# Activation rows turned two pieces ahead in a sorted mixture-of-experts layer, with four smaller moves of order

### Which function is being tuned?

```python
x = x + attn(layernorm(x))
#   q = (h @ Wq + bq) * 8 ** -0.5, k = h @ Wk, v = h @ Wv + bv, 16 heads
#   key allowed if chunk(key) <= chunk(query) (chunks of 100), or key <= query + 50
#   softmax over the allowed keys, @ v, @ Wo + bo
x = x + ffn(layernorm(x))
#   probs = softmax(h @ gate_w.T)            8 experts
#   topk_probs, topk_idx = top_k(probs, 2)
#   y_e = gelu(h @ w1_e.T + b1_e) @ w2_e.T + b2_e      128 -> 512 -> 128
#   out = sum over the two chosen experts of topk_prob * y_e
```

### What does the change do?

- Rows: rows_turn of pieces 0 and 1 both happen in attention's last unit, and step N_STEPS + m turns piece m + 2 instead of piece m + 1. The order of the list on GpSimd, which gathers the rows, stays.
- TensorE's step: the second half of `first` moves behind the last attention values (`values`); only step N_STEPS, pass 0, has any, so these two stand inside piece 0's first layer.
- The first items of the last chain start one step later.
- The loads of the weights of passes 19 and 20 stand after the fifth and the eighth result gather, not both after the eighth.
- The three output stores of the first three query blocks are issued by ScalarE at its end, not by GpSimd between and after its gathers.

```diff
--- before.py
+++ after.py
@@ -135,7 +135,7 @@
                    (_first[NG + 2] + 3, _first[NG + 2] + 4, *(_first[NG + 3] + k for k in (2, 3, 4, 5, 6)))))
         _last = ("choose", "rank")
     else:
-        _when = (N_STEPS + k for k in (1, 2, 3, 4, 5, 6, 7, 7, 8, 9, 10, 10, 11, 11, 12, 13, 14))
+        _when = (N_STEPS + k for k in (2, 3, 4, 5, 6, 7, 7, 8, 8, 9, 10, 10, 11, 11, 12, 13, 14))
         _last = ("gates", "gates_turn", "b2_add")
     for _n, _what in zip(_when, (*NORM_PARTS * ("normalise",), "project", "norm_2", "root_2", "root_2_end", "norm_2x", "x2_turn",
                                  "logits", "route", "shares", "top", *_last)):
@@ -143,6 +143,7 @@
 for _k in range(PLAN_PARTS):
     at_step(FIRST_STEP[-2] + 3 + _k, "plan", _k)
 at_step(FIRST_STEP[-1] + 6, "rows_turn", 0)
+at_step(FIRST_STEP[-1] + 9, "rows_turn", 1)
 at_step(N_STEPS + 11, "x_split", NB - 1)
 for _b in range(NB - 1):
     at_step(N_STEPS + N_SORTED + (6, 8, 9)[_b], "gather", _b)
@@ -151,6 +152,7 @@
     if _t + 2 >= N_SORTED:
         at_step(N_STEPS + _t + 2, "piece_turn", _t)
 LAST_SIDE = max(SIDE)
+LATE_PARTS = {(0, 1, 0): N_PASS - 2, (0, 1, 3): N_PASS - 1}
 
 
 MISC_USERS = ("q_operand", "small_weights", "expert_weights", "project", "x2_turn", "logits", "rank", "gates_turn",
@@ -162,8 +164,8 @@
     for n in range(LAST_SIDE + 1):
         yield from (w for w in SIDE.get(n, ()) if w[0] in MISC_USERS)
         m = n - N_STEPS
-        if 0 < m + 1 < N_SORTED and m >= 0:
-            yield "rows_turn", m + 1
+        if 0 <= m < N_SORTED - 2:
+            yield "rows_turn", m + 2
         if 2 <= m < N_SORTED:
             yield "piece_turn", m - 2
 
@@ -540,12 +542,6 @@
                 else:
                     nc.gpsimd.dma_start(to, w_dram[P * (t - N_SORTED):P * (t - N_SORTED) + P, :]).then_inc(parts_in[t % W_BUFS], 16)
 
-            def send_out(b):
-                pool.wait_ge(out_ready, b + 1)
-                tiles = slice(TB * b, TB * b + TB)
-                nc.gpsimd.dma_start(out.rearrange("a (i p) d -> p (a i) d", p=P)[:, tiles, :], x_sb[:, tiles, :]
-                                    ).then_inc(out_sent, 16)
-
             def load_rows(t):
 
                 pool.wait_ge(misc_filled, MISC_USE["rows_turn", t - 2] if t >= 2 else MISC_USE["q_operand", len(UNITS) - 1])
@@ -588,14 +584,8 @@
                         nc.gpsimd.indirect_dma_start(y_got[:, b, k, i, :], None, y_sorted,
                                                      bass.IndirectOffsetOnAxis(y_index[:, b, k, i:i + 1].bitcast(U32), 0)
                                                      ).then_inc(y_fetched[b], 16)
-                if b == 0:
-                    load_parts(N_PASS - 2)
-                    load_parts(N_PASS - 1)
-                if b == 1:
-                    send_out(0)
-            send_out(1)
-            send_out(2)
-            pool.wait_ge(out_sent, 16 * (NB - 1))
+                        if (b, k, i) in LATE_PARTS:
+                            load_parts(LATE_PARTS[b, k, i])
 
         @block.scalar
         def _(act):
@@ -698,6 +688,13 @@
                         act.wait_ge(ring_drained, s + 1)
                         fs = slice(2 * half, 2 * half + 2)
                         nc.scalar.copy(h_hi[:, m % 2, fs, :], h_sb[:, m % 2, fs, :]).then_inc(h_high, 1)
+
+            for b in range(NB - 1):
+                act.wait_ge(out_ready, b + 1)
+                tiles = slice(TB * b, TB * b + TB)
+                nc.scalar.dma_start(out.rearrange("a (i p) d -> p (a i) d", p=P)[:, tiles, :], x_sb[:, tiles, :]
+                                    ).then_inc(out_sent, 16)
+            act.wait_ge(out_sent, 16 * (NB - 1))
 
         @block.vector
         def _(dve):
@@ -1206,8 +1203,8 @@
                     dve.wait_ge(y_ready, gated)
                 for what, a in sorted(SIDE.get(n, ()), key=lambda w: (w[0] == "o_copy") == (n < N_STEPS)):
                     side(what, a)
-                if 0 <= m < N_SORTED - 1:
-                    split_rows(m + 1)
+                if 0 <= m < N_SORTED - 2:
+                    split_rows(m + 2)
                 if 0 <= m < N_PASS:
                     h_rest(m, 0)
 
@@ -1460,8 +1457,6 @@
                     first(m, 0)
                 for what, a in SIDE.get(n, ()):
                     side(what, a)
-                if 0 <= m < N_PASS:
-                    first(m, 1)
                 if n == 0:
                     weights(7, EARLY_W)
                 if n < N_STEPS:
@@ -1471,8 +1466,10 @@
                     keep_warm(3)
                 for done in values_at(n):
                     values(done)
-                if 0 <= m < N_SORTED - 1:
-                    side("rows_turn", m + 1)
+                if 0 <= m < N_PASS:
+                    first(m, 1)
+                if 0 <= m < N_SORTED - 2:
+                    side("rows_turn", m + 2)
                 if 0 <= m - EXPERT_LAG < N_PASS:
                     second(m - EXPERT_LAG)
                 if 2 <= m < N_SORTED:
```

### What does the profiler show before the change?

The page is one execution under the profiler, slowest core; times in us unless marked ns, Lnnn a source line. Parts: engine busy times, 40 slices in busy tenths (PEclk is TensorE's granted clock), DMA queues, the critical chain, the costliest instruction groups (busy, mean ns, idle before and its releaser), DMA issues.

```text
span 510.6 us, 8600 instructions
## 1 busy us (share of the span) xinstructions
PE 436.1 (85%) x3223; PEld 212.8 (42%) x3223; DVE 292.8 (57%) x727; ACT 404.7 (79%) x499; POOL 145.7 (29%) x152
## 2 busy tenths in 40 slices
PE   1975889879999999899999999997999998899750
PEld 1875222223222323222122212225788886687630
DVE  6798694676534554522475542115778869556571
ACT  1468879878999989999989999998687788678420
POOL 6111000210060000058891432012233420028760
PEclk9998999999999999999999999999899999999895
DMA  7505911000010200014453021604576775764611
GB/s 196 172 22 182 401 39 20 6 8 12 12 54 1 72 6 7 10 35 156 195 227 115 24 71 51 208 6 129 157 246 217 240 242 198 241 226 124 239 57 41
DMA packets 24729, 59.53 MB, mean 117 GB/s; under 512 B 3512, under 2 KB 11112, under 8 KB 20848
## 3 DMA queue, kind: packets, MB, share of 16 engines
q0 software_dynamic: 6992, 37.75, 21.9%
q1 hardware_dynamic: 14480, 14.67, 9.9%
q10 hardware_dynamic: 3216, 6.55, 3.5%
HBM read 35.88 MB, written 20.99 MB: 111 GB/s over the span
## 4 chain that ended last, share of the span: by engine, by line
PE 32%; ACT 27%; issue 13%; POOL 6%; DVE 5%; DMA 0%; ACTq 0%; DVEq 0%; POOLq 0%
ACT probs L673 25%; PE pv L1415 8%; PE ring L1437 7%; PE pv L1453 6%; POOL y_got L588 6%; PE ring L1398 4%; PE misc L1217 3%; DVE probs L1186 1%; PE misc L1307 1%; PE misc L1316 1%; DMA y_got<-y_sorted,y_index 0%; ACT h_sb L695 0%; DVE h_lo L1175 0%; POOL w_parts L541 0%; ACT h_hi L700 0%
## 5 line engine op out<-in xcount | busy, mean ns | idle before, releaser
L673 ACT ACTIVATE probs<-ring 128x1024 f32<-128x1024 f32 (+10 forms) x316 | 270.4, 1024 | 21.7 <-PE ring L1398 20.9
L1415 PE MATMUL pv<-probs,v_op 128*32 128x512 f32 (+11 forms) x1376 | 158.6, 533 | 9.5 <-DVE probs L1186 8.3
L1398 PE MATMUL ring<-q_op,k_op 64*128 64x512 bf16 (+11 forms) x688 | 107.2, 348 | 13.6 <-ACT probs L673 6.5
L1186 DVE TENSOR_TENSOR probs<-probs,mask 128x400 f32<-128x400 f32 (+11 forms) x76 | 46.2, 629 | 73.3 <-ACT probs L673 73.0
L1398 PEld LDWEIGHTS ring<-q_op,k_op 64*128 64x128 bf16 x688 | 27.0, 93 | 143.4 <-ACT probs L673 123.6
L1175 DVE TENSOR_TENSOR h_lo<-h_sb,h_hi 128x1024 fp32r<-128x1024 f32 x42 | 51.1, 1219 | 17.5 <-ACT h_hi L700 17.5
L513 POOL DMA_INDIRECT x_sorted<-xn,slots x24 | 24.6, 1025 | 123.5 <-DVE slots L1075 117.1
L1453 PE MATMUL pv<-h_hi,w_parts 128*128 128x512 f32 x160 | 53.8, 397 | 0.0
L1415 PEld LDWEIGHTS pv<-probs,v_op 128*32 128x32 f32 x1376 | 27.9, 108 | 53.7 <-issue 38.0
L700 ACT CAST h_hi<-h_sb 128x1024 fp32r<-128x1024 f32 x42 | 44.1, 1050 | 1.3
L695 ACT ACTIVATE h_sb<-ring,b_of 128x512 f32<-128x512 f32 x52 | 32.9, 683 | 14.6 <-PE ring L1437 13.3
(11 more groups left out here) (199 smaller groups left out, 479.9 us busy)
## 6 DMA issues: line engine op xcount, KB each, us to landing
w_dram<-w_out POOLq DMA_DIRECT2D x8, 1024.0 KB, 4.2
w_parts<-w_dram POOLq DMA_DIRECT2D x8, 1024.0 KB, 5.4
x_sorted<-o_sb ACTq DMA_DIRECT2D x1, 6400.0 KB, 22.5
raw<-in_L_ffn_w_dram SPq DMA_DIRECT2D x16, 256.0 KB, 4.4
y_sorted<-y_rows SPq DMA_DIRECT2D x13, 256.0 KB, 5.6
sums<-o_sb SPq DMA_DIRECT2D x128, 16.0 KB
xnT<-gates_dram SPq DMA_DIRECT2D x8, 256.0 KB, 3.6
x_sb<-_attn_hidden_states_dram SPq DMA_DIRECT2D x4, 256.0 KB, 3.6
```

The costliest lines, as they stand in the source:

```text
L673: nc.scalar.activation(to, of, ACT.Exp).then_inc(ring_drained, 1)
L1186: nc.vector.tensor_tensor(p_cols, p_cols, mask[:, kt:kt + 1, m0:m0 + c1 - c0].to_broadcast([P, G, c1 - c0]), ALU.min).then_inc(masked, 1)
L1398: ins = nc.tensor.matmul(to, k_op[rows, 2 * g + c, P * kt:P * kt + P], q_op[rows, u % 2, c, c0:QB], start=True, stop=True, tile_position=( ...
L1415: ins = nc.tensor.matmul(pv[32 * k:32 * k + 32, c0:QB], v_op[:, kt, col:col + 32], probs[:, n % 3, k, c0:QB], start=(kt == 0), stop=(kt == ...
```

### What were the times without the change?

| What | Value |
|---|---|
| Median of 3 runs | 511.92 us |
| Profiled execution, its own time | 512.29 us |
| Its span in the trace | 510.6 us, granted TensorE clock 0.976 |
| TensorE matmuls busy | 436.1 us (85%) |
| ScalarE busy | 404.7 us (79%) |
| VectorE busy | 292.8 us (57%) |
| GpSimd busy | 145.7 us (29%) |
| TensorE busy from 363 to 396 us | 33.00 of 33.00 us, clock 1.00 |
| TensorE busy from 414 to 437 us | 20.24 of 23.00 us, clock 1.00 |
| GpSimd busy from 456 to 476 us | 16.41 of 20.00 us |

### Faster or slower?

New time over old: 1.0964, so slower.

The kernel after took 561.58 us, the median of four runs (558.91 to 563.41), against 511.89 us before, also the median of four: a ratio of 1.0964, with a 95% interval of 1.0903 to 1.1024. It is 9.6% slower, nearly 50 us, above the top of the predicted range.

A forecast was written before the change was run, and what follows sets the result against it. The prediction took TensorE to set the pace in the expert passes, with late gathers of rows now making it wait. 511.9 + 28 of waits - 5 of gains = 535 us, range 519 to 545 us.

The forecast's parts named there:

- the gather of rows would be late: In the passes, rows wanted at 415.93 us land at about 419.4 us, so TensorE stands for 3.5 us.
- the wait would come back in every pass: Next gather waits for the second layer behind the late turn; nine turns, passes 2 to 10, are hit: 31.5 us.
- the gains: Split waits in passes 0 and 1, one beside the last chain's routing, and the store issue go: together about 5 us.
- the wait of a pass: TensorE's wait for late rows at each turn in passes 2 to 10: 3.5 us each.
- the cut: Transfers may get through a little sooner in a longer pass, so 28 us is counted instead of 31.5.
- 0.83 us was for the output stores: The store issue between the result gathers goes, on the chain that sets the end: 0.83 us gained.
- the wait for the split in pass 1: Turning rows two ahead takes the split wait out of passes 0 and 1: 1.76 + 1.82 us gained.
- the earlier load of the weights of pass 19: Loading the weights of pass 19 earlier brings nothing that the prediction can see.
- the last attention values inside piece 0: Placing these values inside piece 0 brings nothing that the prediction can see.
- +28 and -5: Whole kernel: 28 us added by waits for rows in nine passes, about 5 us gained elsewhere.

### Why was the prediction right in direction and half the size?

The main cause of the slowdown: the change turns each piece's rows one pass sooner, but GpSimd still gathers them behind a gather of weights that waits for the second layer. With the rows turned one ahead again the kernel took 501.7 us instead of 561.6, and with two ahead kept and only GpSimd's list changed, so that the rows are asked for ahead of that wait, it took 498.4 us. A pass without side work grew from 6.4 to 13.6 us. Of the 7.2 us, 4.4 us are wait for the rows. Another 2.6 us are there because TensorE's clock was at half after the wait: the turn took 1.09 us, against 0.63 us behind a wait at the full clock, and the second layer 4.93 instead of 2.76 us. The last 0.2 us are the turn's start, which nothing overlaps behind a wait (0.63 instead of 0.44 us in the chain). Nine such passes took 122.5 us instead of 63.1, 59.4 us more. It is less than 9 x 7.2 = 65 us because before they also held side work, which now lies in the shadow of the waits, and the gap of 1.82 us with the slow stretch behind it, which the other moves took out.

Point by point:

- Right: that the gather of rows would be late, that the wait would come back in every pass and not fade, and that it would outweigh the gains. The nine passes from the third on waited 3.5 to 4.7 us each.
- Mis-sized: the wait of a pass. The prediction took 3.5 us, and cut the sum of nine from 31.5 to 28 us because transfers might get through sooner in a longer pass. The trace shows ten waits and 40.1 us, 38.5 of them in the nine passes. The 3.5 us was read at a pass whose turn stood behind 0.81 us of extra matmuls for the routing. That very pass waited 3.60 us, but an ordinary pass wants its rows 0.81 us sooner, which gives 4.3 us. And the cut was not to be had: with the transfers at half of their old load, the gather still took 5.9 us from issue to landing, as before. The tenth wait, 1.6 us in pass 0, was missed: the gather of the third piece's rows stands behind weights that wait for the end of attention.
- Missed outright, and the larger error: the clock. The prediction priced a wait as the time of the wait, and put the work behind it at its old length. The kernel after does that work at 0.50 to 0.54 of the full clock, which costs 9 x 2.6 = 23 us. With the waits filled by idle matmuls the clock stayed at 1.00 and the kernel took 542.0 us instead of 561.6. The Trainium skill, TensorE: Matmul & The Clock Gate, HAM oscillation, tells of a kernel whose waits for transfers between short groups of matmuls put the array's clock at half each time; this trace agrees, with a turn of 1.08 to 1.09 us and a clock of 0.50 in the second layer behind each of the nine waits, and 1.00 throughout a pass once the wait was filled. Behind the wait of 1.6 us, in pass 0, the turn took 0.63 us. The trace of the kernel before had the sign of it: behind its gap of 1.82 us the first layer took 4.30 us instead of some 2.8, at a granted clock of 0.50 from 360.0 to 362.2 us.
- Mis-sized: the gains, taken as 5 us. Of these, 0.83 us was for the output stores leaving GpSimd. That move alone took the kernel before from 513.5 to 503.6 us, 10 us. It wasn't the issue between the gathers: in its place GpSimd's sequencer now stands for 1.22 us in the chain. The gain is at the end of the kernel, where SyncE stood 7.8 us before and 0.2 us with the stores on ScalarE.
- Put down to the wrong move: the wait for the split in pass 1, 1.82 us. It was to go because the rows are turned two ahead, but it was gone with the rows turned one ahead too. By the traces what took it out is a move that the prediction didn't price, the last chain starting one step later: its first item no longer stands ahead of the split on VectorE. That move wasn't tried alone. What turning two ahead itself gains with the list in order isn't shown: 501.7 and 498.4 us are 3 us apart, but their intervals overlap.
- Not contradicted: that the earlier load of the weights of pass 19 and the last attention values inside piece 0 bring nothing. Neither was tried alone. With the rows turned one ahead the change took 501.7 us, and with the stores alone 503.6 us, within their intervals.

The sum as the profiled executions have it: up to 356.1 us the two kernels are level (the wait of 1.6 us in pass 0 stands where the gap of 1.76 us was), the nine passes add 59.4 us, and the rest is 11.8 us shorter, 8.2 of them at the end. 510.6 + 59.4 - 11.8 = 558.2 us, the span of the kernel after. The prediction had +28 and -5 in their place.

### What carries over to other kernels?

When work is moved ahead, look at the in-order list of the engine that fetches its data: a fetch that stands behind a wait for the very stage that now needs it closes a loop, and its whole latency (here 5.9 us) then stands in the chain of every pass. Price a wait of TensorE not by its length alone: if the clock falls in it, add what the work behind it loses at half the clock, here 2.6 us on a wait of 4.4 us, and look in the trace of before for a gap that shows this. When a stage is moved ahead, the fetch that feeds it should be moved with it.

### What did the runs show of the hardware that was not expected?

Issue to landing of a gather of 256 KB of rows did not fall when the transfers had less to do: a median of 5.9 us in the kernel with the rows turned one ahead again, where the transfers were busy 0.73 of the time from 363 to 391 us (239 GB/s), and 5.9 us in the kernel after, where they were at 0.36 (114 GB/s) in that window. What stayed the same in both is that 1 MB of weights was issued 1.25 us ahead on the same queue. Gathers of rows with no weights just ahead of them landed sooner. There are 13 of them in the traces of the kernels before and after and of those that took 501.7, 498.4 and 542.0 us, and they landed 3.2 to 3.6 us after their issue; those right behind weights took 4.8 to 7.5 us. So the weights ahead probably make up the difference, but no run moved them alone. The Trainium skill, DMA: Bandwidth & Descriptors, Two DMAs through the same engine are not ordered, says that descriptors of one queue of a DMA engine start in order, and these landing times agree with that.

Idle matmuls in the waits paid: 17 in each of ten passes, 3.8 to 4.0 us of work that nobody reads, made the kernel some 20 us faster.

Stores of 256 KB issued by GpSimd landed 2.8 to 3.6 us after their issue, those by ScalarE after 2.3 to 2.7 us, yet the end of the kernel came 10 us sooner with ScalarE. The difference lies behind the landing, in the 7.8 us that SyncE stood at the end; the profile names TensorE's sequencer as what it waited for, which had long been done with its work, so what held the end isn't settled.
